# The backtrack of an alignment: POOL multiplies the choices by the row numbers, VectorE compares with one operand and multiplies by the product

### What does this kernel compute?

```python
R = _dtw_cost(_pairwise_euclidean(small, large))
def step(carry, _):
    i, j, done = carry
    ...
    choice = jnp.argmin(jnp.stack([cd, cu, cl]))   # diagonal, up, left
    ni = jnp.where(choice <= 1, i - 1, i)
    nj = jnp.where((choice == 0) | (choice == 2), j - 1, j)
    ...
_, (i_idx, j_idx, valid) = lax.scan(step, init, None, length=L)
expanded = jnp.zeros((T_large, d)).at[j_idx].add(small[i_idx] * valid[:, None])
```

### What was edited?

POOL multiplies each column of marks in `Vcol` in place by the row numbers, 55 operations of 128 x 188, once all marks are placed. On VectorE the comparison of the row numbers with the current row becomes a `tensor_scalar` with the one operand `rows`, where it was a `scalar_tensor_tensor` that also multiplied by `rows`. Its result `upto` lies in bank 7 of PSUM, where `mrow` lay in SBUF. The multiply with maximum that follows takes `upto` and the product column, and waits on a new semaphore for that column. `same` in PSUM is declared and not used; the second maximum reads the constant `same` from SBUF as before.

```diff
--- before.py
+++ after.py
@@ -129,6 +129,8 @@
         live_i = sb("live_i", [1, 4], I32)
         PS = st.enter_context(nc.psum_tensor("PS", [128, 8, 512], F32))
 
+        upto = PS[:, 7, 128:128 + BR]
+        same = PS[:, 7, 384:416]
         H = HS[:, 0:NT * 128].rearrange("p (t d) -> p t d", t=NT)
         SQ = HS[:, NT * 128:2 * NT * 128].rearrange("p (t d) -> p t d", t=NT)
         ckT = HS[:, 0:NB * KC].rearrange("p (b k) -> p b k", b=NB)
@@ -242,6 +244,7 @@
         v_u = sem("choice_made")
         v_put = sem("choice_placed")
         b_g = sem("back_mask")
+        b_col = sem("back_column")
         b_max = sem("back_blockmax")
         b_t = sem("back_transposed")
         b_e = sem("back_max")
@@ -436,6 +439,10 @@
                 pool.tensor_tensor(slot(diff[:, (t - 1) // 2 % 3], t - 1), Rv[:, t - 1, 1:SW], Rv[:, t - 1, 0:BR],
                                    ALU.subtract).then_inc(v_g, 1)
 
+            for i in range(NQ - 1):
+                if i == 0:
+                    pool.wait_ge(v_put, 16 * puts)
+                pool.tensor_tensor(Vcol[:, NQ - 1 - i, :], Vcol[:, NQ - 1 - i, :], C("rows"), ALU.mult).then_inc(b_col, 1)
             pool.wait_ge(x_ps, 2)
             pool.memset(gT.rearrange("p n a (b q) -> p (n a b) q", q=64)[:, :, NQ:64], 0.0)
             pool.memset(oT, 0.0).then_inc(pool_late, 1)
@@ -1056,9 +1063,10 @@
             for n in range(NQ - 1):
                 if n:
                     dve.wait_ge(b_e, n)
-                dve.scalar_tensor_tensor(mrow[:], C("rows"), E[:, NQ - n:NQ - n + 1], C("rows"), ALU.is_le, ALU.mult).then_inc(b_g, 1)
+                dve.tensor_scalar(upto, C("rows"), E[:, NQ - n:NQ - n + 1], None, ALU.is_le).then_inc(b_g, 1)
                 dve.wait_ge(b_g, n + 1)
-                dve.tensor_tensor_reduce(mrow[:], mrow[:], Vcol[:, NQ - 1 - n, :],
+                dve.wait_ge(b_col, n + 1)
+                dve.tensor_tensor_reduce(mrow[:], upto, Vcol[:, NQ - 1 - n, :],
                                          1.0, 0.0, ALU.mult, ALU.max, vmax[:]).then_inc(b_max, 1)
                 dve.wait_ge(b_max, n + 1)
 
```

### What does the profiler show before the change?

How to read it: one execution, slowest core, us unless ns; L and a number is a source line. 1 busy time by engine, 2 the same in 40 slices (tenths; PEclk the granted TensorE clock), 3 DMA queues, 4 the chain that set the end, 5 groups by cost and what they waited for, 6 DMA issues and landing times.

```text
span 555.8 us, 7106 instructions
## 1 busy us (share of the span) xinstructions
PE 380.7 (69%) x2427; PEld 248.6 (45%) x2427; DVE 338.6 (61%) x979; ACT 212.8 (38%) x374; POOL 78.7 (14%) x88
## 2 busy tenths in 40 slices
PE   1696684888880330003996999965668646999996
PEld 0343232444430120001884677734557535666664
DVE  4542366999980688886941428587664255764553
ACT  3286364788871030000912433422555522322221
POOL 9000012344430000000000000004433300000000
PEclk9999695555555585555796899965887676999999
DMA  9989787433555533300009000000000000000001
GB/s 275 381 260 264 183 190 169 146 129 144 159 142 123 148 130 132 128 3 0 2 26 372 14 0 1 2 0 0 2 1 2 2 4 0 2 0 1 1 1 33
DMA packets 36024, 49.62 MB, mean 89 GB/s; under 512 B 4239, under 2 KB 33408, under 8 KB 35600
## 3 DMA queue, kind: packets, MB, share of 16 engines
q1 hardware_dynamic: 35984, 49.12, 29.5%
HBM read 37.94 MB, written 5.88 MB: 79 GB/s over the span
## 4 chain that ended last, share of the span: by engine, by line
PE 42%; DVE 32%; DMA 9%; SPq 5%; issue 5%; ACT 5%; POOL 3%; DVEq 0%; ACTq 0%; POOLq 0%
PE PS L606 10%; SPq L398 5%; PE PS L616 5%; DVE R L1039 4%; DVE mrow L1059 4%; PE PS L578 4%; DMA dist<-CA 4%; PE PS L774 4%; PE PS L776 4%; DVE mrow L1061 3%; PE PS L730 3%; DVE PS L1027 3%; PE PS L495 3%; POOL CA L447 3%; PE PS L502 2%
## 5 line engine op out<-in xcount | busy, mean ns | idle before, releaser
L1127 DVE SCALAR_TENSOR_TENSOR X<-PS,sm,X 128x128 f32<-128x128 f32 x128 | 36.0, 344 | 36.0 <-PE PS L606 35.7
L511 PEld LDWEIGHTS PS<-R,cst 128*128 128x128 f32 x138 | 33.1, 298 | 49.7 <-DVE R L1039 38.8
L436 POOL TENSOR_TENSOR diff<-R 128x188 f32<-128x188 f32 x70 | 34.8, 498 | 115.4 <-DVE PS L1032 114.0
L511 PE MATMUL PS<-R,cst 128*128 128x1 f32 x138 | 38.7, 349 | 16.0 <-DVE R L1039 8.7
L1039 DVE TENSOR_TENSOR_SCAN R<-PS,R 128x188 f32<-128x188 f32 x70 | 42.2, 603 | 5.9 <-ACT R L817 5.8
L447 POOL TENSOR_TENSOR CA<-CA,mrun 112x2000 f32<-112x2000 f32 x8 | 28.2, 3528 | 118.6 <-DVE mrun L1213 118.6
L495 PE MATMUL PS<-CA,cst 128*64 128x376 f32 x128 | 29.3, 539 | 21.5 <-ACT CA L804 12.6
L564 PE MATMUL PS<-HS,cst 128*128 128x456 f32 x4 | 3.4, 1007 | 58.1 <-DVE HS L1071 58.1
L1018 DVE TENSOR_SCALAR CA<-PS,st 128x376 f32<-128x376 f32 x32 | 19.3, 609 | 37.2 <-PE PS L502 25.2
L964 ACT ACTIVATE CA<-PS 128x448 f32<-128x448 f32 x32 | 17.4, 543 | 56.4 <-PE PS L776 53.2
L730 PE MATMUL PS<-cst,CA 112*125 112x112 f32 x128 | 25.3, 368 | 19.8 <-ACT CA L929 19.1
(11 more groups left out here) (178 smaller groups left out, 759.5 us busy)
## 6 DMA issues: line engine op xcount, KB each, us to landing
VM<-in_ctxT SPq DMA_DIRECT2D x8, 752.0 KB, 10.0
CA<-in_ctx SPq DMA_DIRECT2D x1, 6000.0 KB
R<-in_ctx SPq DMA_DIRECT2D x1, 6000.0 KB
dist<-CA SPq DMA_DIRECT2D x32, 165.4 KB
R<-dist SPq DMA_DIRECT2D x7, 661.5 KB, 9.2
VM<-R SPq DMA_DIRECT2D x56, 82.2 KB, 2.2
CA<-in_ctxT SPq DMA_DIRECT2D x4, 752.0 KB, 11.5
VM<-in_ctxT SPq DMA_DIRECT2D x4, 744.0 KB, 8.5
```

The source lines that it names most:

```text
L436: pool.tensor_tensor(slot(diff[:, (t - 1) // 2 % 3], t - 1), Rv[:, t - 1, 1:SW], Rv[:, t - 1, 0:BR], ALU.subtract).then_inc(v_g, 1)
L511: pe.matmul(PS[:, 7, t:t + 1], C("shift"), Rv[:, t, BR:BR + 1], start=True, stop=True).then_inc(w_shift, 1)
L1127: ins = dve.scalar_tensor_tensor(X[:, 4 * th + t, :], PS[:, 6 + th, 128 * t:128 * t + 128], cf[:, 4 * th + t, e:e + 1], X[:, 4 * th + t, : ...
```

### How fast was the old version?

| what | before |
|---|---|
| time, median of 3 runs | 558.78 us (556.32 to 560.21) |
| time of the profiled execution | 557.62 us |
| span of its trace | 555.8 us |
| VectorE busy | 338.6 us (61%) |
| POOL busy | 78.7 us (14%) |
| 184.40 to 257.60 us: VectorE busy | 65.43 us in 333 instructions |
| the same stretch: POOL busy | 0.00 us |
| the same stretch: TensorE busy | 9.53 us |

### What did the forecast say?

The backtrack's serial VectorE loop of 55 columns was taken to set the end; -0.3 us (comparison) + 0.1 us (first wait) + 2.6 us (waits behind POOL) made +2.4 us, hence 561.2 us, range 556.5 to 567.5 us.

### Did it help?

| what | before | after |
|---|---|---|
| time, median (lowest to highest) | 557.51 us (556.32 to 560.21), 5 runs | 563.56 us (559.52 to 564.32), 5 runs |
| time of the profiled execution | 557.62 us | 559.52 us |
| span of its trace | 555.8 us | 557.7 us |
| first comparison to the table behind the backtrack, by the trace | 184.60 to 257.57 us: 72.97 us | 182.48 to 260.90 us: 78.42 us |

A forecast was written before the change was run, and what follows sets the result against it.

The forecast's parts named there:

- the size of the loss, 2.4 us: Backtrack: comparison -0.3 us, first wait for POOL +0.1 us, second maximum's waits +2.6 us, summing to +2.4 us.
- The loop is the path that sets the end: Backtrack: 55 columns of 1.33 us, serial on VectorE with hardly any idle time; every nanosecond counts 55 times.
- The comparison gains 5 ns a column, 0.3 us in all: Backtrack's comparison: one tensor operand, PSUM output at the slow pace; a guess of 5 ns off 415, 0.3 us.
- The first maximum stays at 353 ns: Backtrack's multiply with maximum: unchanged at 353 ns; the first column waits about 0.1 us for POOL's first product.
- The wait behind a product costs 21 x 0.25 = 5.2 us, of which half is counted: Second maximum: waits on average half of a 498 ns product in some 21 columns, 5.2 us; 2.6 us counted.
- The discount: Second maximum beside POOL: only half of the 5.2 us of waits is counted, 2.6 us.
- The slower rival: Second maximum: waits in step with POOL take most of a product, 9.4 us, 568 us; slower by over 1%: 0.33.
- the faster one: Comparison at the fast pace gives 5.2 us back, about 553.5 us without waits; faster by over 1%: 0.10.

The follow-up runs named there:

- the old loop: Kernel before, old comparison and multiply in SBUF, with POOL making the same 55 products beside it into scratch, unused though VectorE waits for each; 566.63 us (1 run).

### Why was the prediction right?

The prediction was 561.2 us with a range of 556.5 to 567.5 us, on the ground that the loop gains almost nothing and loses a few microseconds to POOL. Measured were 563.56 us. The direction and the mechanism were right; the size of the loss, 2.4 us, was set at half of the 4.9 us by which the kernel became slower. A little luck brought the time itself nearer: the 2.4 us were added to 558.78 us, the median of three runs, where five runs gave 557.51 us. Whether the loss is over 1% is not settled by these runs, since the interval reaches from 0.45% to 1.28%; the chances given, 0.57 for within 1% and 0.33 for slower than that, left room for both.

**The main cause.** In the changed kernel the backtrack's second maximum, which reads two operands in SBUF, is held while POOL's products read SBUF: 0.48 us instead of 0.19 us in the columns beside the products, 5.1 us in the backtrack. With one of its operands copied to PSUM, and nothing else altered, the kernel took 557.55 us, level with the kernel before (ratio 0.9986, interval 0.9961 to 1.0012). With POOL writing scratch memory for 24.3 us instead of multiplying, no such operation was longer than 194 ns (one run). So it is POOL's reading, against a second SBUF operand, and not POOL's being busy. Nor is it a clash over the same tensor: the comparison reads `rows`, which POOL's products read as well, and it kept 417 ns beside them. A POOL operation that reads SBUF and writes nothing there was not run.

**The loop is the path that sets the end: right.** The backtrack grew by 5.45 us (72.97 to 78.42 us) and the time by 0.9%, 4.9 us: what the serial loop loses is not made up behind it.

**The comparison gains 5 ns a column, 0.3 us in all: nearly right.** It gained nothing; it took 417 ns after 415. The reason given, that an output in PSUM keeps it at the slow pace, was shown by writing the result to SBUF: the same comparison then took 319 ns. Dropping the second operand was worth nothing here, with the output in PSUM. The Trainium skill, "VectorE: DVE Perf Modes", section "What auto-detection actually checks", asks for source and destination in SBUF for this pace; 319 against 417 ns agrees.

**The first maximum stays at 353 ns: right** (354 ns). It waited 0.2 us for the first product, where 0.1 us was assumed.

**The wait behind a product costs 21 x 0.25 = 5.2 us, of which half is counted: the mis-sized term.** The discount had no row behind it; measured were 5.1 us. That the 5.2 us before the discount come so close is luck, since both of its factors were off: in place of 21 waits of 0.25 us there were 18 of 0.29 us. A product took 0.54 us from start to start, not 498 ns, so POOL worked for 29.7 us and not 27.4. A column lengthens by its wait until it lasts exactly three products (1.62 us = 3 x 0.54 us, where 1.33 us lies between two and three), so the 55 products span 18 columns and the wait is the same in each but the first, not a random part of a product. With the measured terms the sum is 0.1 + 0.05 + 0.2 + 5.1 = 5.45 us, which on 557.51 us is 562.96 us.

**The slower rival, 568 us by waits of 0.45 us, and the faster one, 553.5 us by a fast comparison: neither came.** The waits did lock in step with POOL, but at 0.29 us. The comparison ran fast only with its result in SBUF, and there it is held by POOL itself: with the result moved there, the comparison and the first maximum took about 0.6 us each beside the products, and the backtrack 77.36 us, hardly less than the 78.42 us of the changed kernel.

### What carries over to other kernels?

Before work is put on POOL beside a serial loop of VectorE, list the loop's operations that read two tensors from SBUF or run at the fast SBUF-to-SBUF pace: each can be held by a POOL operation that reads SBUF, the small ones no less than the large ones. An operand kept in PSUM takes an operation off this list, and here one copy of a 32-column constant was enough; but a result kept in PSUM also takes an element-wise operation off the fast pace (417 ns against 319). A serial loop that falls into step pays up to the next whole product in every column, as here from 1.33 to 1.62 us, so the loss is better estimated by rounding the column up than by half a product. Such a loss appeared in no list of waits here: compare the shortest and longest duration of an operation that the change did not touch.

### What did the runs show of the hardware that was not expected?

- The loop and POOL fall into step. In the changed kernel every column beside POOL takes three products, 1.62 us, and the same operation is held each time. In the two other kernels, whose first maximum reads both its operands from SBUF beside the products (the changed loop with the comparison's result in SBUF, and the old loop), it is three products as well, 1.74 and 1.84 us, though the products themselves are lengthened there.
- The hold is one-sided for a short operation: POOL's products started 0.54 us apart whether the 0.19 us operation had one or two operands in SBUF. Longer operations held POOL as well: beside the fast comparison to SBUF the 55 products took 31.9 us, beside the old comparison 33.7 us, against 29.7 us.
- A product holds VectorE for a part of its listed duration only, and the records tell for which. In the changed kernel the second maximum that starts at 185.23 us ends at 185.71 us; less its usual 0.19 us it was let go at 185.52 us, 0.14 us before the end of the product that it met (the first line below, 185.09 to 185.67 us). The same working gives 0.14 to 0.15 us for all 18 held second maxima of this kernel and for the 36 held first maxima of the two runs with the comparison's result in SBUF. It also tells why the second maximum was spared in those two: with the result of the new comparison in SBUF one started at 185.40 us, 0.15 us before the end of the product under way (the second line below, 184.86 to 185.55 us), and took 0.20 us. For the comparisons the working gives 0.20 us, so the point depends on the operation.

```profile
185.09 0.58 POOL L445 TENSOR_TENSOR VM<-VM,cst 128x188 f32<-128x188 f32 x1
```

```profile
184.86 0.69 POOL L445 TENSOR_TENSOR VM<-VM,cst 128x188 f32<-128x188 f32 x1
```
